# A decoder layer on eight cores: the table that orders each engine's work, with new numbers

### What does this kernel compute?

```python
q, k, v = (hidden_states @ _dequant(codes, scales) for q, k, v)   # 512 -> 4096, 1024, 1024
q, k = _rope(q), _rope(k)                                         # 32 query heads, 8 key heads, 128 wide
scores = jnp.einsum('bhqd,bhkd->bhqk', q, k) * scale + mask       # 64 x 64, causal
out = jnp.einsum('bhqk,bhkd->bhqd', softmax(scores), v)
x = _layernorm(x + out @ _dequant(o_codes, o_scales))
x = _layernorm(x + cross_attention(ctx_4096, x, ctx_4096))
x = _layernorm(x + ffn(x))                                        # gated, 512 -> 1376 -> 512
```

### What was edited?

Every number of `AT`, `BEGIN` and `ONCE` is replaced. The numbers of a group now repeat every 39.5 instead of every 19.8; since only the order counts, this in itself does nothing. What changes is the order of the steps in the lists of VectorE, ScalarE, TensorE and GpSimd. The steps, the engine each runs on, the tiles and the semaphores are the same.

```diff
@@ -69,39 +69,39 @@
 
 
 AT = {
-    "project": (0.00, 0.86, 3.84, 4.99, 10.38, 10.63, 10.85, 11.89, 11.89, 12.97, 16.19, 16.33),
-    "scale": (0.46, 4.31, 9.21, 11.08, 16.59, 17.01),
-    "sum": (13.09, 16.04, 18.55, 18.13, 18.67, 18.96, 21.24, 21.98, 23.73,
-            22.02, 24.75, 26.44, 27.15, 28.33, 29.40, 30.42, 31.57, 32.82),
-    "center": (11.28, 16.34, 20.14),
-    "center_out": (45.27,),
-    "scale_low": (51.31,),
-    "scale_high": (65.00,),
-    "cross_k": (31.34,),
-    "cos_k": (40.71,),
-    "swap_k": (31.34,),
-    "finish_k": (43.87,),
-    "cross_q": (-20.00, -19.72),
-    "cos_q": (24.50, 37.31),
-    "swap_q": (13.23, 22.57),
-    "finish_q": (-19.99, -0.96),
-    "scores": (34.67,),
-    "top": (48.80,),
-    "exp": (38.90, 39.75),
-    "inverse": (51.56,),
-    "normalise": (15.19,),
-    "turn_v": (43.01,),
-    "copy_v": (46.23,),
-    "turn_p": (45.57,),
-    "copy_p": (46.29,),
-    "values": (51.03, 56.65),
-    "split_high": (52.57, 61.02),
-    "split_low": (67.71, 72.76),
-    "output": (57.89, 62.10, 67.46, 74.84),
-    "load": (-22.30,),
+    "project": (0.00, 2.52, 3.48, 6.20, 18.92, 22.94, 25.51, 32.27, 34.93, 35.69, 36.34, 38.53),
+    "scale": (-8.42, -4.69, 13.41, 13.88, 20.53, 24.01),
+    "sum": (0.78, 3.50, 5.65, 5.57, 5.91, 6.64, 13.15, 13.54, 14.93,
+            13.63, 16.58, 23.94, 25.46, 26.77, 28.64, 28.09, 32.87, 36.23),
+    "center": (-9.96, 4.57, 9.85),
+    "center_out": (70.58,),
+    "scale_low": (90.19,),
+    "scale_high": (94.79,),
+    "cross_k": (33.98,),
+    "cos_k": (32.26,),
+    "swap_k": (35.09,),
+    "finish_k": (45.79,),
+    "cross_q": (-25.13, -19.59),
+    "cos_q": (17.87, 43.41),
+    "swap_q": (17.18, 32.53),
+    "finish_q": (-24.87, -5.30),
+    "scores": (71.68,),
+    "top": (64.45,),
+    "exp": (64.95, 64.95),
+    "inverse": (73.46,),
+    "normalise": (30.14,),
+    "turn_v": (83.40,),
+    "copy_v": (90.04,),
+    "turn_p": (89.90,),
+    "copy_p": (91.66,),
+    "values": (113.94, 117.76),
+    "split_high": (101.42, 109.30),
+    "split_low": (105.03, 121.17),
+    "output": (119.23, 129.37, 132.05, 155.77),
+    "load": (7.56,),
 }
-BEGIN = (-23.80, -3.95, 15.73, 35.48, 55.26, 75.11, 94.90, 114.77)
-ONCE = {"mask": 8.41, "context": 146.57, "context_turned": 100.92, "context_low": 126.18, "context_turned_low": 150.94}
+BEGIN = (0.00, 39.19, 78.81, 118.34, 157.86, 197.46, 237.21, 276.90)
+ONCE = {"mask": -1.73, "context": 342.24, "context_turned": 249.60, "context_low": 367.85, "context_turned_low": 291.79}
 
 
 def order(*names):
```

### Where does the old version spend its time?

How to read it: one execution, slowest core, us unless ns; L and a number is a source line. 1 busy time by engine, 2 the same in 40 slices (tenths; PEclk the granted TensorE clock), 3 DMA queues, 4 the chain that set the end, 5 groups by cost and what they waited for, 6 DMA issues and landing times.

```text
span 240.2 us, 4489 instructions; the slowest of 8 cores (235.8 to 240.2 us)
## 1 busy us (share of the span) xinstructions
PE 202.9 (84%) x1488; PEld 131.3 (55%) x1496; DVE 188.8 (79%) x371; ACT 130.1 (54%) x372; POOL 84.0 (35%) x97
## 2 busy tenths in 40 slices
PE   7376576689899799799799886999999988899980
PEld 2244364546656656656656543644355667687750
DVE  0389999995999999999999966844778787533374
ACT  2534476545627647658566475440389887433330
POOL 8426447225335427327227224360243231000002
PEclk9769799967999999999999997999999999999997
DMA  5999999999999999999899991000000000000002
GB/s 123 170 173 167 166 186 178 156 203 194 191 192 168 179 220 166 193 197 218 127 152 199 206 199 39 0 0 3 0 0 4 1 3 3 0 3 0 3 0 87
DMA packets 8085, 26.83 MB, mean 112 GB/s; under 512 B 1184, under 2 KB 1632, under 8 KB 8064
## 3 DMA queue, kind: packets, MB, share of 16 engines
q0 software_dynamic: 3744, 14.81, 37.2%
q1 hardware_dynamic: 3696, 11.35, 21.8%
q10 hardware_dynamic: 624, 0.39, 0.8%
HBM read 40.77 MB, written 0.59 MB: 172 GB/s over the span
## 4 chain that ended last, share of the span: by engine, by line
PE 66%; issue 13%; DVE 10%; ACT 4%; DMA 3%; POOL 2%; POOLq 0%; ACTq 0%; DVEq 0%
PE ring L797 10%; PE ring L798 8%; PE ps_o L852 5%; PE acc L809 5%; PE acc L810 5%; PE acc L811 5%; PE ps_s L824 4%; PE ring L878 4%; DMA w<-in_w_qkv 3%; PE acc L929 2%; PE acc L930 2%; PE ps_p L841 2%; PE acc L901 2%; PE ring L920 2%; PE ring L921 2%
## 5 line engine op out<-in xcount | busy, mean ns | idle before, releaser
L797 PE MATMUL ring<-xh,w 128*128 128x256 f16 x192 | 48.8, 288 | 22.0 <-issue 14.9
L425 ACT ACTIVATE part<-ring,sc_qkv 128x256 f32<-128x256 f32 x48 | 23.0, 479 | 50.7 <-PE ring L798 48.5
L589 DVE SCALAR_TENSOR_TENSOR part<-ring,sc_qkv,part 128x256 f32<-128x256 f32 x96 | 45.0, 475 | 5.6 <-ACT part L425 5.1
L798 PE MATMUL ring<-xl,w 128*128 128x256 f16 x192 | 48.8, 289 | 0.0
L797 PEld LDWEIGHTS ring<-xh,w 128*128 128x128 f16 x192 | 19.7, 103 | 38.7 <-issue 26.9
L371 POOL TENSOR_TENSOR q_rot<-q_rot,q_sw 128x512 f32<-128x512 f32 x16 | 20.4, 1275 | 31.7 <-DVE q_rot L290 24.6
L290 POOL TENSOR_TENSOR q_js<-q_all,table 128x512 f32<-128x512 f32 x16 | 21.2, 1323 | 21.1 <-DVE q_all L589 21.1
L809 PE MATMUL acc<-wo,oh 128*128 128x512 f16 x64 | 25.6, 400 | 0.0
L810 PE MATMUL acc<-wo_low,oh 128*128 128x512 f16 x64 | 25.3, 395 | 0.0
L811 PE MATMUL acc<-wo,ol 128*128 128x512 f16 x64 | 25.0, 391 | 0.0
L443 ACT ACTIVATE prob<-ps_s,top 128x64 f32<-128x64 f32 x64 | 19.1, 325 | 7.5 <-DVE top L632 7.5
(11 more groups left out here) (126 smaller groups left out, 467.6 us busy)
## 6 DMA issues: line engine op xcount, KB each, us to landing
s_rows<-s_parts SPq DMA_DIRECT2D x8, 1024.0 KB, 18.3
w<-in_w_qkv POOLq DMA_DIRECT2D x6, 768.0 KB, 27.3
wo<-in_w_out POOLq DMA_DIRECT2D x8, 512.0 KB, 29.4
w<-in_w_ffn POOLq DMA_DIRECT2D x5, 768.0 KB, 17.8
w<-in_w_qkv POOLq DMA_DIRECT2D x6, 256.0 KB, 11.8
x<-in_x_t SPq DMA_DIRECT2D x2, 256.0 KB, 5.5
r<-in_x_nat SPq DMA_DIRECT2D x1, 512.0 KB, 23.1
x<-in_ctx_nat SPq DMA_DIRECT2D x1, 512.0 KB, 11.7
```

Source lines behind the costliest of these rows:

```text
L425: nc.scalar.activation(part[:, n % 3, 0, :], ring[2 * n % RING][:, 0:TOK], ACT.Copy, scale=sc_qkv[:, g, i, 0:1]).then_inc(act_scaled, 1)
L589: nc.vector.scalar_tensor_tensor(out, ring[(2 * n + c // 2) % RING][:, c % 2 * TOK:(c % 2 + 1) * TOK], sc_qkv[:, g, block_i, c:c + 1], par ...
L797: nc.tensor.matmul(out, lhs, xh[:, c, :], start=True, stop=False)
L798: m = nc.tensor.matmul(out, lhs, xl[:, c, :], start=False, stop=True)
```

### How long did it take before?

| | before |
|---|---|
| time, median of 3 runs | 242.13 us |
| the profiled execution | 242.01 us |
| its span, slowest core | 240.2 us |
| TensorE matmul busy | 202.9 us (84%) |
| VectorE busy | 188.8 us (79%) |
| ScalarE busy | 130.1 us (54%) |
| GpSimd busy | 84.0 us (35%) |
| mean granted TensorE clock, slowest core | 0.952 |

### What happened to the run time?

Faster: a run takes 4.9% less time than it did.

The changed kernel took 231.74 us (median of 5 runs, 228.91 to 233.51) against 242.13 us; the ratio is 0.951, with a 95% interval of 0.944 to 0.958.

The account below looks back on a forecast made before the run. VectorE was taken to bound the kernel between 60 and 140 us, TensorE close behind. Six groups at 1.5 us less gave 9 us, start and drain 1.5 us: 242.1 - 10.5 = 231.6 us, range 227.5 to 237.5 us.

Parts of the forecast that it names:

- Main cause: Attention groups: VectorE operations with two SBUF operands wait until GpSimd's is done, 2.0 us a group; most should go.
- Why VectorE is no longer second: First cross product, after block 1's last sum: a load now stands ahead of it, so scale_low on VectorE should start first.
- TensorE as the next limit: Attention groups: TensorE close behind VectorE's 15.3 us, at most 16.0 us of a group's 17.29; 15.8 us a group taken.
- The path to the end: Whole attention part: about six full groups save 9 us, start and drain some 1.5 us more.
- start and drain: Outside the about six full groups: some 1.5 us more saved.
- late loads: GpSimd issues each group's weights about 17 us later for the first; some groups' 3 us late would give 247 us; slower: 0.10.
- The later parts keep their lengths: Cross attention and the feed-forward part, after the attention groups: lengths unchanged.

### Why was the prediction right?

Forecast were 231.6 us, 10.5 us less than before; measured were 231.74 us. The mechanism is right. That the number fits to 0.2 us is luck: up to VectorE's last sum the kernel gained more than forecast, and at the end of the part, where the slowest cores wait for a transfer that the forecast had no term for, it lost the surplus again.

- **Main cause: right.** The forecast said that VectorE's instructions with two SBUF operands waited for GpSimd, 2.0 us a group, and that most of it would go. In the trace of before the k_rot products (in seven of eight groups) and the scaling of wo (in three to five) waited 10.3 to 12.2 us a core; after, these and the instructions that now stand in their places (the multiplication into wo_low, the addition into k_rot) wait 1.1 to 3.9 us. The group fell from 17.29 to 15.35 us, by 1.94 us. Two runs show that the waits are the cost. With three of VectorE's steps moved in the old order, and the lists of the other engines as before, the groups in which nothing else interfered fell from 17.29 to 15.71 us. With one such wait (0.9 us in six groups) put back into the new order by swapping one sum with the scaling of wo, the end of the attention part (the start of VectorE's last residual addition in it) came 4.3 us later on the median core and the kernel took 235.75 instead of 233.28 us.
- **Why VectorE is no longer second: right.** The load that now stands ahead of GpSimd's first cross product lets the multiplication into wo_low start 0.22 us before it; GpSimd waits instead (2.13 us for 1.27), which holds up nothing that VectorE waits for. With the load issued earlier again, VectorE was the one to wait in two groups of six, and the kernel took 236.81 us. The Trainium skill, "SBUF — State Buffer", section "SBUF: two separate sides", has the rule: the pair of ports that VectorE and GpSimd share is an "exclusive lock", and of a VectorE instruction with two SBUF inputs and a GpSimd instruction that reads SBUF, the one that starts first holds it for the whole instruction. The trace agrees, in either order: before, the scaling of wo ended 1.08 us (for its 1.21) after GpSimd's addition beside it had ended; after, GpSimd's product ended 1.13 us (for its 1.27) after wo_low's multiplication had. By the starts that the trace shows the rule does not hold everywhere: with the load issued earlier, GpSimd's product started 0.17 us ahead of wo_low and waited all the same in four groups of six (2.52 us).
- **TensorE as the next limit: mis-sized, and not shown.** The forecast put VectorE's own work at 15.3 us a group, but took 15.8, since TensorE had been busy 18.56 of 20 us. The group came to 15.35 us, with VectorE busy 15.31 us of it and TensorE 15.30. So TensorE's work fits into 0.45 us less than its busy time of before, whose matmul ends are modelled, seemed to say, which made the forecast 2.7 us too small over its six groups. Which of the two engines bounds the group now is open.
- **The path to the end: the step that failed.** The forecast added 1.5 us for start and drain to six groups' 9 us, and had no term for a transfer that is late on some cores. VectorE's last sum came 17.1 us earlier on the median core (143.9 to 126.9 us), over eight groups and not six; but the stretch from there to the end of the attention part did not shorten: it was 23.0 to 23.5 us over the cores before and 24.1 to 30.2 after. The DMA engines were full before and after (a share of 1.00 and 0.99 between 20 and 140 us), and the last load of the part landed at about 146 us in both kernels. On the two slowest cores VectorE waited 7.8 us for rows of scales, of which one transfer took 31 us to land, and there the stretch is 30.2 us. So the median core ended the part 14.5 us earlier, 4 us more than forecast, and the slowest core, which is the metric, only 11.8 us, in the executions that left a trace. The forecast had named late loads as the way to a slower kernel, but meant the weights, which were in time. With the feed-forward loads issued later no core waited for the rows, but a new collision with GpSimd (the scaling of wo took 4.99 us) filled their place, and the kernel took 229.50 us; how much of the surplus the transfers cost is left open.
- **What the forecast left out: the rest of the table.** It priced the waits as if any order without them would do. Moving three of VectorE's steps in the old table took the same waits out and gave 246.97 us, because the rows of scales then came too late; with a fourth step moved to give them time it took 241.19 us, because VectorE then waited for ScalarE, in one group for a step that ScalarE's fixed list holds until a transfer has landed, and for GpSimd at the end. The new lists of TensorE and ScalarE without the new ones of VectorE and GpSimd took 266.31 us; the converse was not run. So the waits are the cost that was removed, and the new order of all four lists is what turned it into time; the gain cannot be split between the two.
- **The later parts keep their lengths: right**, 71.3 us before and after.

### What carries over to other kernels?

Where two engines block each other, read which of the two starts first: one instruction more or less between the release and the start decides who waits, and the wait should fall on the engine that nobody waits for. A wait taken off the busiest engine is worth only what the other fixed lists and the transfers can follow; look at the leads of the transfers before counting on it, and at the DMA share: here it was full before the change, and the last load landed no earlier after it. And when the metric is the slowest of several cores, read the gain on the median core too: the difference shows a limit that only some cores meet.

### What did the runs show of the hardware?

- With the load issued earlier, and a step that takes 8 off the weights ("center") still running on VectorE, GpSimd's product and the multiplication into wo_low behind it started 0.15 to 0.18 us apart in each of six groups, GpSimd first, and either could be the one that waited: GpSimd (2.52 us) in four groups, VectorE (2.29 us) in two, the first and the fifth on every core. What decides there is not seen in the trace.
- With the feed-forward loads issued later, VectorE's scaling of wo, started at 134.35 us, took 4.99 us: through the end of GpSimd's issuing of loads (to 136.1 us) and the product behind it (136.12 to 138.25 us), though it had started 1.77 us ahead of that product. The one before it, wo_low, had run at its full speed (1.21 us) beside the same issuing. In the changed kernel a wo_low that started at 128.25 us, 0.38 us ahead of GpSimd's product for the context, took 3.61 us. Whether the issuing or an early start of the product held them is open.
- While core 1 of the changed kernel waited for its rows, TensorE ran dry, and its granted clock fell to half. Two stretches (length, PE, PEld, DVE, ACT, POOL, clock, DMA share, GB/s):

```profile
136.00:141.00 5.00, 0.95 (x2) 0.83 (x3) 4.25 (x5) 1.66 (x12) 0.00 (x0) 0.72 0.91 150
141.00:145.00 4.00, 4.00 (x12) 1.68 (x11) 0.89 (x2) 2.25 (x8) 2.87 (x2) 0.50 0.25 55
```

TensorE worked for 0.95 us of 5, and then ran at the lower of its two levels (1.2 GHz) for 4 us: in the chain of waits a product with wo took 0.43 us there and 0.22 us after 145 us. A late transfer thus costs more than its wait.
